# Loading adj in two-tile pieces of 512 columns, placing two sums earlier, and a new order of the first steps

## The chip, the cores and the metric

One Trainium2 chip, one core. The metric is the device time of one execution in microseconds (us), as the median of the runs. Engines: TensorE (PE), VectorE (DVE), ScalarE (ACT), GpSimd (POOL) and SyncE (SP), which issues the DMAs.

## The reference

Inputs are x (4096 x 128, float32), adj (4096 x 4096, float32, entries 0 or 1), weights W0, W1, Wg (128 x 128) and biases. Two blocks, each with a layer norm in front and the input added behind:

```
h = relu(layernorm(x))
for W, b in ((W0, b0), (W1, b1)):          # graph attention, twice
    A = softmax(where(adj > 0, h @ h.T / sqrt(128), -9e15))
    A = 0.5 * A + 0.5 * I                  # the first nf rows of A: the identity
    h = relu(A @ (h @ W.T + b))
x = x + h
h = relu(layernorm(x))                     # graph convolution
a = adj + I;  a = a * rsqrt(rowsum(a))[:, None] * rsqrt(rowsum(a))[None, :]
out = x + (a @ h) @ Wg.T + bg
```

nf is the number of entries other than zero in column 0 of adj.

## The kernel before

The 4096 rows are eight blocks (NB) of 512 rows (BW), 32 tiles of 128 rows, 16 units of two tiles. The scores h @ h.T are symmetric, so the two attention layers walk the list SEQ: for block b the units u from 2b to 15, 72 units in all. Scores are made for a unit of 256 x 512, each as three products of a high and a low part (float32r). ACT takes the exponential, DVE multiplies by the transposed adj (the mask), PE adds exp times features into pAcc (mix). A unit off the diagonal (it is in PAIR) is used a second time: PE turns the exponentials (turn_exp), DVE masks them with the mirror part of adj (mask_turned), and PE makes the sums of another block (mix_turned), which DVE adds up (keep_first_part) and closes with a small stand-in term (make_rest). The entries of REST_AT say behind which unit (b, v), v = u - 2b, each make_rest stands; rest_ready counts them. The sums lie in the places that later pieces of adj overwrite.

adj comes in during the first attention layer only. The list LOADS holds the pieces in order: ("rows", b, tt, c, wide) is one tile of 128 rows and wide x 512 columns, ("cols", b, u, c, 2) is two tiles of 128 rows and 512 columns. SP loads a piece into one of three places (CHUNKS = 3), ACT casts it to 8 bits with a row sum (cast_adj), and SP turns it into adjT with a transposing DMA (turn_adj). SP's queue runs turn_adj(k), then load_adj(k + 3), and so on; turn_adj waits for the cast, and place_free makes it wait for the place too. X_AFTER puts loads of x behind certain pieces. NEEDS[g] says how many pieces must have landed for unit g. casts_at is a table worked out beforehand that puts the casts behind the exponentials on ACT's queue, by a pace (PACE, LEAD), at most three a unit, and not before the places in HELD are due (may_cast). Before unit 1 all pieces are one tile by 512 columns and have places of their own (BEGIN = 8; the fourth of each four is chunk_last).

At the start PE turns the three weights and the first 512 rows of h; ACT casts four pieces, copies the weights out and makes the high part of x (high_of_x); DVE makes the low parts (W0T_low, low_of_x, W1T_low); PE then runs the first scores and the first feature products (make_feat), which wait for both low weights. ACT loads its function table ahead of its first activation.

The second attention layer and the graph convolution (L1424, L1425) read adjT from the chip's own memory; the change doesn't touch them.

Of the kernel before, what the change touches and what calls it, by code (L numbers as in the profile page):

```python
# [5 lines left out]
ALU = mybir.AluOpType  # L6
ACT = mybir.ActivationFunctionType
AX_X = mybir.AxisListType.X
F32 = mybir.dt.float32
# [5 lines left out]
P = 128  # L15
# [8 lines left out]
def build(nc, x, adj, W0, b0, W1, b1, Wg, bg, out):  # L24
# [5 lines left out]
    RT = BW // P  # L30
    UNITS = NJ // 2
    CC = 1024
    CHUNKS, NATS = 3, 4
# [13 lines left out]
    with ExitStack() as ctx:  # L47
        base = -(-nc.sbuf_base // 32) * 32
        at = {"next": base}
        SIZE = {F32: 4, F32R: 4, U8: 1, U16: 2, I32: 4}  # L50

        def place(name, shape, dt, offset=None):
            n = SIZE[dt]
            for s in shape[1:]:
                n *= s
            n = -(-n // 32) * 32
            if offset is None:
                offset = at["next"]
                at["next"] += n
            return nc.alloc_sbuf_tensor_at(name, list(shape), dt, offset=offset), offset, offset + n  # L60
# [9 lines left out]
        ones, _, _ = place("ones", [P, P], F32)  # L70
# [16 lines left out]
        largest, _, _ = place("largest", [P, 1], F32)  # L87
# [8 lines left out]
        W1T_high, _, o = place("W1T_high", [P, P], F32R, offset=o)  # L96
        W1T_low, _, o = place("W1T_low", [P, P], F32R, offset=o)
# [59 lines left out]
        def bank(name, shape):  # L157
            return ctx.enter_context(nc.psum_tensor(name, shape, F32))
# [4 lines left out]
        pMisc = bank("pMisc", [P, BW])  # L163

        def sem(name):
            return ctx.enter_context(nc.semaphore(name))
# [5 lines left out]
        zeroed, consts_ready, node_ready = sem("zeroed"), sem("consts_ready"), sem("node_ready")  # L172
        x_stats_made, x_means_made, x_var_ready = sem("x_stats_made"), sem("x_means_made"), sem("x_var_ready")
        x_rstd_ready, h_ready, h_ready_late = sem("x_rstd_ready"), sem("h_ready"), sem("h_ready_late")
        w_turned, w_high_ready, w_low_ready = sem("w_turned"), sem("w_high_ready"), sem("w_low_ready")
# [79 lines left out]
        LOADS, NEEDS = [], []  # L255
        for b, u in SEQ:
            if u % 4 == 0 or u == 2 * b or (b == 0 and u in (2, 6)):
                wide = 2 if u % 4 == 0 and (b > 0 or u >= 8) else 1
                LOADS += [("rows", b, tt, u // 2, wide) for tt in range(RT)]
            NEEDS.append(len(LOADS))  # L260
            if u >= 2 * b + 2:
                LOADS.append(("cols", b, u, b, 2))
# [2 lines left out]
        STEP_LOADS = [min(k for k, load in enumerate(LOADS) if load[1] == b) for b in range(NB)]  # L265


        REST_AT = {(1, 4): 1, (2, 4): 2, (2, 5): 3, (3, 4): 4, (4, 4): 5, (5, 4): 6}

        def unit_at(b, v):  # L270
            return SEQ.index((b, 2 * b + v))

        HELD = [(STEP_LOADS[2], unit_at(0, UNITS - 1)), (STEP_LOADS[5], unit_at(4, 0)), (STEP_LOADS[7], unit_at(6, 0))]
        HELD += [(k, unit_at(*[bv for bv, r in REST_AT.items() if r == (b if kind == "rows" else 6)][0]))
                 for k, (kind, b, at, c, wide) in enumerate(LOADS)
                 if (kind == "rows" and 0 < b < NB - 2 and c + wide == NB) or (kind, b) == ("cols", 6)]

        def may_cast(k, g):

            return all(kk + min(CHUNKS, NATS) > k or at + 3 <= g for kk, at in HELD)  # L280

        PACE, LEAD, MOST, FIRST_CASTS = 2.95, 10.0, 3, 2
        casts_at, spent, k = [], 0.0, 0
# [10 lines left out]
        def load_tiles(k):  # L294

            kind, b, at, _, _ = LOADS[k]
            return (RT * b + at,) if kind == "rows" else (2 * at, 2 * at + 1)

        def chunk_of(k):

            if k < BEGIN:
                rows = chunk_last[:, :] if k % RT == RT - 1 else chunk[:, k % RT, :]
                return rows[:, k // RT * BW:(k // RT + 1) * BW]
            return chunk[:, (k - BEGIN) % CHUNKS, 0:LOADS[k][4] * BW]

        def nat_of(k):
            if k < BEGIN:
                return nat_first[:, k % RT, k // RT * BW:(k // RT + 1) * BW]
            return nat[:, k % NATS, 0:LOADS[k][4] * BW]

        def has_loaded(eng, k):
            if k < BEGIN:
                eng.wait_ge(first_loaded[k], 16)
            else:
                eng.wait_ge(chunk_loaded[(k - BEGIN) % CHUNKS], 16 * ((k - BEGIN) // CHUNKS + 1))

        def has_landed(eng, k):
            if k < BEGIN:
                eng.wait_ge(first_landed[k], 16)
            else:  # L320
                eng.wait_ge(landed[k % NATS], 16 * ((k - BEGIN) // NATS + 1))
# [100 lines left out]
        def _(sp):  # L422
# [12 lines left out]
            def place_free(k):  # L435

                kind, b, at, c, wide = LOADS[k]
                if (kind, b, at) == ("cols", 0, 12):
                    sp.wait_ge(h_turned, 5)
                if k == STEP_LOADS[2]:  # L440
                    sp.wait_ge(h_turned, GROUPS)
                    sp.wait_ge(feat_ready[0], GROUPS)
                    sp.wait_ge(rows_ready, 1)
                    for kk in range(BEGIN):
                        sp.wait_ge(first_landed[kk], 16)
                if kind == "rows" and 0 < b < NB - 2 and c + wide == NB:
                    sp.wait_ge(rest_ready, b)
                if k == STEP_LOADS[5]:
                    sp.wait_ge(turned_used[0], 2 * PAIRS_BEFORE[4])
                if (kind, b) == ("cols", 6):  # L450
                    sp.wait_ge(rest_ready, 6)
                if k == STEP_LOADS[7]:
                    sp.wait_ge(part_kept[0], PAIRS_BEFORE[6])
# [81 lines left out]
            b = NB - 1  # L535
# [91 lines left out]
        def _(act):  # L627
# [3 lines left out]
            def cast_adj(k):  # L631
                kind, b, at, c, wide = LOADS[k]
                has_loaded(act, k)
                if k >= BEGIN + NATS:
                    has_landed(act, k - NATS)
                if kind == "rows":
                    t, = load_tiles(k)
                    nc.scalar.activation(nat_of(k), chunk_of(k), ACT.Copy, accum_out=deg_part[:, t, c:c + 1]).then_inc(cast_done, 1)  # L638
                else:
                    to = nat_of(k).rearrange("p (n a j) -> p a n j", n=2, a=2)  # L640
                    rows = chunk_of(k).rearrange("p (a n j) -> p a n j", n=2, a=2)
                    for a, t in enumerate(load_tiles(k)):
                        last = nc.scalar.activation(to[:, a, :, :], rows[:, a, :, :], ACT.Copy, accum_out=deg_part[:, t, c:c + 1])  # L643
                    last.then_inc(cast_done, 1)

            def high_of_x(grp):
                act.wait_ge(h_turned, grp + 1)
                nc.scalar.activation(high[:, grp * BW:(grp + 1) * BW], turn_bank(grp), ACT.Relu).then_inc(high_ready, 1)

            act.wait_ge(deg_zeroed, 1)  # L650
            for k in range(RT):
                cast_adj(k)
            act.wait_ge(w_turned, 3)
            nc.scalar.activation(W0T_high[:, :], pMisc[:, 0:P], ACT.Copy).then_inc(w_high_ready, 1)
            nc.scalar.activation(W1T_high[:, :], pMisc[:, P:2 * P], ACT.Copy).then_inc(w_high_ready, 1)
            nc.scalar.activation(WgT[:, :], pMisc[:, 2 * P:3 * P], ACT.Copy).then_inc(w_high_ready, 1)
            high_of_x(0)

            def high_of_h1(b):
                act.wait_ge(h1_turned, b + 1)  # L660
# [88 lines left out]
        def _(dve):  # L749
# [14 lines left out]
            def x_normal(grp):  # L764
                dve.wait_ge(x_rstd_ready, grp + 1)
                for t in range(RT * grp, RT * (grp + 1)):
                    last = nc.vector.tensor_scalar(h_in[:, t, :], x_in[:, t, :], x_mv[:, t, 0:1], x_rstd[:, t:t + 1],
                                                   ALU.subtract, ALU.mult)
                last.then_inc(h_ready, 1)

            def low_of_x(grp):
                cols = slice(grp * BW, (grp + 1) * BW)
                dve.wait_ge(high_ready, grp + 1)
                nc.vector.scalar_tensor_tensor(out=low[:, cols], in0=turn_bank(grp), scalar=0.0,  # L774
                                               in1=high[:, cols].bitcast(F32), op0=ALU.max,
                                               op1=ALU.subtract).then_inc(low_ready, 1)
# [26 lines left out]
            def prepare_at(u):  # L803
# [12 lines left out]

            x_variances(0)
            x_normal(0)
            dve.wait_ge(w_high_ready, 3)
            nc.vector.tensor_tensor(W0T_low[:, :], pMisc[:, 0:P], W0T_high[:, :].bitcast(F32), ALU.subtract)\  # L820
                .then_inc(w_low_ready, 1)
            low_of_x(0)
            x_variances(1)
            x_normal(1)
            nc.vector.tensor_tensor(W1T_low[:, :], pMisc[:, P:2 * P], W1T_high[:, :].bitcast(F32), ALU.subtract)\
                .then_inc(w_low_ready, 1)
            x_variances(2)
            dve.wait_ge(bias_loaded, 32)
            dve.wait_ge(feat_ones, 1)
# [241 lines left out]
            def first():  # L1071
                for g, (b, u) in enumerate(SEQ):
# [20 lines left out]
                    if b == 0 and u % 2 == 0 and EARLY <= u // 2 + 2 < GROUPS:  # L1093
                        x_variances(u // 2 + 2)
                    if (b, v) in REST_AT:
                        make_rest(REST_AT[b, v])

# [424 lines left out]
```

## Time and profile before

| | us |
|---|---|
| median of 3 runs | 953.93 (947.97, 953.93, 954.39) |
| the profiled execution | 954.42 |
| its span | 952.5 |
| PE busy | 927.1 (97%) |
| DVE busy | 576.7 (61%) |
| ACT busy | 403.2 (42%) |
| POOL busy | 63.5 (7%) |

The span is the time from the first to the last recorded instruction of the profiled execution; the 1.9 us around it belong to the measured time as well. Busy time is the sum over an engine's instructions; matmuls overlap in the pipeline, so PE's is no measure of its peak. A line such as L1317 is a line of the kernel's file.

### The profile page before, as it was taken

To read this page: it belongs to the slowest core of one execution; us is meant where nothing else is said; L and a number is where in the kernel's file an instruction comes from. 1 tells how busy PE (TensorE), PEld (TensorE's weight loads), DVE (VectorE), ACT (ScalarE), POOL (GpSimd) and SP (SyncE) were. 2 spreads that over 40 slices of the span, in tenths; PEclk is the share of its full clock that TensorE was granted. 3 is DMA by queue.
4 is the path that set the end of the run, shared out by engine and by line. 5 is a ranking of instruction groups with operands and counts; after the bars stand their busy time and mean duration, and the time that the engine had idled before them with its cause. 6 is when DMAs were issued, how large, how long until landed. Compare 5 with 4: busy or idle time off the path is not lost.

```text
span 952.5 us, 16937 instructions
## 1 busy us (share of the span) xinstructions
PE 927.1 (97%) x6710; PEld 855.4 (90%) x6710; DVE 576.7 (61%) x1153; ACT 403.2 (42%) x721; POOL 63.5 (7%) x65
## 2 busy tenths in 40 slices
PE   5999999999999999999999999999999999899998
PEld 4889999999899999989999999999999999788886
DVE  4556565566466556676555665665766677945543
ACT  3556565565565556421111211211212122586664
POOL 2233300000000000004100000000000000000000
PEclk9999999999999999999999999999999999999999
DMA  7899999997999989500000000000000001301000
GB/s 182 193 241 256 216 234 235 227 211 193 225 220 231 235 177 229 136 7 2 1 4 12 12 2 1 12 12 12 12 1 12 23 12 34 111 12 34 14 21 24
DMA packets 110995, 95.94 MB, mean 101 GB/s; under 512 B 73280, under 2 KB 84288, under 8 KB 110912
## 3 DMA queue, kind: packets, MB, share of 16 engines
q1 hardware_dynamic: 110400, 94.60, 41.4%
q8 instruction: 55, 0.90, 0.4%
q14 instruction: 28, 0.23, 0.1%
q0 software_dynamic: 80, 0.02, 0.1%
q10 hardware_dynamic: 432, 0.20, 0.1%
HBM read 73.81 MB, written 4.19 MB: 82 GB/s over the span
## 4 chain that ended last, share of the span: by engine, by line
PE 87%; DMA 6%; DVE 2%; issue 2%; ACT 1%; SPq 1%; ACTq 0%; DVEq 0%
PE pAcc L1317 25%; PE pMisc L1400 19%; PE pTurn L1387 9%; PE pS L1229 6%; PE pS L1231 6%; PE pS L1230 6%; PE pS L1425 6%; PE pS L1424 6%; DMA chunk<-in_adj_dram 5%; DMA chunk_last<-in_adj_dram 1%; SPq L464 1%; PE pMisc L1409 1%; DVE mixed L871 0%; DVE prob L1060 0%; ACT nat L643 0%
## 5 line engine op out<-in xcount | busy, mean ns | idle before, releaser
L672 ACT ACTIVATE prob<-pS 128x1024 f32<-128x1024 f32 x144 | 147.3, 1023 | 403.9 <-PE pTurn L1387 353.8
L1317 PE MATMUL pAcc<-feat,prob 128*128 128x129 f32 x2304 | 283.6, 276 | 2.6 <-DVE prob L1060 2.4
L1317 PEld LDWEIGHTS pAcc<-feat,prob 128*128 128x128 f32 x2304 | 268.7, 192 | 9.9 <-DVE prob L1060 9.6
L1060 DVE TENSOR_TENSOR prob<-prob,adjT 128x1024 f32<-128x1024 f32 x144 | 176.7, 1227 | 82.9 <-ACT prob L672 56.7
L1387 PE MATMUL pTurn<-ident,prob 128*128 128x128 f32 x896 | 134.6, 273 | 3.4 <-ACT prob L672 3.4
L1229 PE MATMUL pS<-high 128*128 128x512 f32 x288 | 126.5, 439 | 4.5 <-DVE low L774 4.5
L1400 PE MATMUL pMisc<-feat,turned_prob 128*128 128x129 f32 x896 | 118.4, 275 | 0.0
L1400 PEld LDWEIGHTS pMisc<-feat,turned_prob 128*128 128x128 f32 x896 | 113.1, 191 | 4.8 <-DVE tiny_row L835 0.2
L1231 PE MATMUL pS<-high,low 128*128 128x512 f32 x288 | 114.1, 396 | 0.0
L1230 PE MATMUL pS<-low,high 128*128 128x512 f32 x288 | 113.5, 394 | 0.0
L1387 PEld LDWEIGHTS pTurn<-ident,prob 128*128 128x128 f32 x896 | 105.8, 142 | 5.9 <-ACT prob L672 3.9
L1068 DVE TENSOR_TENSOR turned_prob<-pTurn,adjT 128x512 f32<-128x512 f32 x112 | 77.4, 691 | 48.3 <-PE pTurn L1387 46.8
L1424 PE MATMUL pS<-adj_wide,z_high 128*128 128x512 f32 x256 | 103.0, 402 | 2.0 <-DVE adj_wide L1197 2.0
L1425 PE MATMUL pS<-adj_wide,z_low 128*128 128x512 f32 x256 | 102.0, 398 | 0.0
L726 ACT ACTIVATE adj_wide<-adjT 128x512 fp32r<-128x512 uint8 x140 | 84.6, 628 | 40.1 <-PE pS L1425 40.1
L1068 DVE TENSOR_TENSOR spare<-pTurn,adjT 128x512 f32<-128x512 f32 x88 | 60.7, 689 | 53.4 <-PE pTurn L1387 52.4
L1400 PE MATMUL pMisc<-feat,spare 128*128 128x129 f32 x704 | 92.9, 274 | 0.0
L1400 PEld LDWEIGHTS pMisc<-feat,spare 128*128 128x128 f32 x704 | 88.8, 191 | 3.6
L638 ACT ACTIVATE nat<-chunk 128x1024 uint8<-128x1024 f32 (+1 forms) x80 | 73.9, 925 | 33.9 <-DMA chunk<-in_adj_dram 33.5
L643 ACT ACTIVATE nat<-chunk 128x512 uint8<-128x512 f32 x112 | 69.3, 621 | 33.5 <-DMA chunk<-in_adj_dram 33.4
L1197 DVE CAST adj_wide<-adjT 128x512 fp32r<-128x512 uint8 x116 | 48.9, 426 | 49.0 <-PE pS L1425 48.9
L1231 PEld LDWEIGHTS pS<-high,low 128*128 128x128 f32 x288 | 54.6, 190 | 12.7
(158 smaller groups left out, 755.5 us busy)
## 6 DMA issues: line engine op xcount, KB each, us to landing
chunk<-in_adj_dram SPq DMA_DIRECT2D x112, 512.0 KB, 5.0
chunk<-in_adj_dram SPq DMA_DIRECT2D x30, 256.0 KB, 3.4
adjT<-nat SPq DMA_TRANSPOSE x136, 4.2
x_in<-in_x_dram SPq DMA_DIRECT2D x8, 256.0 KB, 5.3
x_block<-in_x_dram SPq DMA_DIRECT2D x8, 256.0 KB, 2.7
x_scratch<-mixed SPq DMA_DIRECT2D x8, 256.0 KB, 2.2
x<-x_scratch SPq DMA_DIRECT2D x8, 256.0 KB, 5.4
out_dram<-res SPq DMA_DIRECT2D x7, 256.0 KB, 2.1
```

The costliest lines, as they stand in the source:

```text
L672: nc.scalar.activation(expo, pS[:, g % 2, :, :], ACT.Exp, scale=SCALE).then_inc(exp_ready[L], 1)
L726: nc.scalar.activation(slot(k).rearrange("p (s i) -> p s i", s=2), adj_tile(b, t), ACT.Copy).then_inc(wide_by_act, 1)
L1060: nc.vector.tensor_tensor(halves(weights), halves(expo), adj_unit(b, u), ALU.mult).then_inc(prob_ready[L], 1)
L1068: nc.vector.tensor_tensor(turned(L, b, k), pTurn[:, :].rearrange("p (c j) -> p c j", c=2), adj_unit(u // 2, 2 * b + k)[:, :, u % 2, :], AL ...
L1229: nc.tensor.matmul(dst, a_high, b_high, start=True, stop=False)
L1230: nc.tensor.matmul(dst, a_high, b_low, start=False, stop=False)
L1231: return nc.tensor.matmul(dst, a_low, b_high, start=False, stop=True)
L1317: mm = nc.tensor.matmul(pAcc[:, t // 2, (t % 2) * W:(t % 2 + 1) * W], prob[:, buf, h, t * P:(t + 1) * P], feat[:, 2 * u + h, :], start=(fi ...
L1387: mm = nc.tensor.transpose(pTurn[:, (2 * c + h) * P:(2 * c + h + 1) * P], prob[:, 0, h, (2 * k + c) * P:(2 * k + c + 1) * P], ident[:, :])
L1400: mm = nc.tensor.matmul(pMisc[:, t * W:(t + 1) * W], turned(L, b, k)[:, c, t * P:(t + 1) * P], feat[:, RT * b + 2 * k + c, :], start=(k == ...
L1424: nc.tensor.matmul(agg_bank(b), z_high[:, t, :], slot(k), start=(t == 0), stop=False)
L1425: nc.tensor.matmul(agg_bank(b), z_low[:, t, :], slot(k), start=False, stop=(t == NJ - 1)).then_inc(adj_used, 1)
```

## The change

In the list of loads, every group of four one-tile pieces of 512 columns, other than the first two groups of block 0, becomes two two-tile pieces of 512 columns. make_rest(1) moves from unit (1, 4) to unit (1, 1), make_rest(2) from (2, 4) to (2, 1), and casts into a held place may follow two units behind instead of three up to block 5. The wait for the sixth rest names the column piece by its column as well. At the start ACT runs a one-column copy of ones into largest, then three casts, the high part of x, the three weight copies, and then the fourth cast; DVE makes the low part of x, then both low weights, then the second group of x.

```
-                wide = 2 if u % 4 == 0 and (b > 0 or u >= 8) else 1
-                LOADS += [("rows", b, tt, u // 2, wide) for tt in range(RT)]
+                if (b, u) in ((0, 0), (0, 2)):
+                    LOADS += [("rows", b, tt, u // 2, 1) for tt in range(RT)]
+                elif u % 4 == 0 and (b > 0 or u >= 8):
+                    LOADS += [("rows", b, tt, u // 2, 2) for tt in range(RT)]
+                else:
+                    LOADS += [("cols", b, 2 * b + s, u // 2, 2) for s in range(2)]
...
-        REST_AT = {(1, 4): 1, (2, 4): 2, (2, 5): 3, (3, 4): 4, (4, 4): 5, (5, 4): 6}
+        REST_AT = {(1, 1): 1, (2, 1): 2, (2, 5): 3, (3, 4): 4, (4, 4): 5, (5, 4): 6}
...
-            return all(kk + min(CHUNKS, NATS) > k or at + 3 <= g for kk, at in HELD)
+            return all(kk + min(CHUNKS, NATS) > k or at + (3 if at >= unit_at(5, 0) else 2) <= g for kk, at in HELD)
...
-                if (kind, b) == ("cols", 6):
+                if (kind, b) == ("cols", 6) and c == 6:
...
+            act.wait_ge(consts_ready, 1)
+            nc.scalar.activation(largest[:, :], ones[:, 0:1], ACT.Copy)
             act.wait_ge(deg_zeroed, 1)
-            for k in range(RT):
+            for k in range(RT - 1):
                 cast_adj(k)
+            high_of_x(0)
             act.wait_ge(w_turned, 3)
             nc.scalar.activation(W0T_high[:, :], pMisc[:, 0:P], ACT.Copy).then_inc(w_high_ready, 1)
             nc.scalar.activation(W1T_high[:, :], pMisc[:, P:2 * P], ACT.Copy).then_inc(w_high_ready, 1)
             nc.scalar.activation(WgT[:, :], pMisc[:, 2 * P:3 * P], ACT.Copy).then_inc(w_high_ready, 1)
-            high_of_x(0)
+            cast_adj(RT - 1)
...
             x_normal(0)
+            low_of_x(0)
             dve.wait_ge(w_high_ready, 3)
             nc.vector.tensor_tensor(W0T_low[:, :], pMisc[:, 0:P], W0T_high[:, :].bitcast(F32), ALU.subtract)\
                 .then_inc(w_low_ready, 1)
-            low_of_x(0)
+            nc.vector.tensor_tensor(W1T_low[:, :], pMisc[:, P:2 * P], W1T_high[:, :].bitcast(F32), ALU.subtract)\
+                .then_inc(w_low_ready, 1)
             x_variances(1)
             x_normal(1)
-            nc.vector.tensor_tensor(W1T_low[:, :], pMisc[:, P:2 * P], W1T_high[:, :].bitcast(F32), ALU.subtract)\
-                .then_inc(w_low_ready, 1)
```

## Rows read from the trace of the kernel before

**Rows 1.** The page: busy time of the matmuls; the casts of two-tile pieces.
```profile
PE 927.1 (97%) x6710; PEld 855.4 (90%) x6710; DVE 576.7 (61%) x1153; ACT 403.2 (42%) x721; POOL 63.5 (7%) x65
...
L643 ACT ACTIVATE nat<-chunk 128x512 uint8<-128x512 f32 x112 | 69.3, 621 | 33.5 <-DMA chunk<-in_adj_dram 33.4
```

**Rows 2.** Waits of PE, whole span: us in total, times, longest.
```profile
PE pS L1229 <- DVE low L774: 4.5, 2, 4.0
```

**Rows 3.** Waits of PE, 40 to 415 us, and two of them in its timeline.
```profile
PE pTurn L1387 <- ACT prob L672: 3.4, 3, 1.2
PE pAcc L1317 <- DVE prob L1060: 1.3, 3, 0.6
PE pS L1229 <- DVE low L774: 0.5, 1, 0.5
...
45.30 0.66 PE L1387 MATMUL pTurn<-ident,prob 128*128 128x128 f32 x4 [1.22 <-ACT prob L672]
...
261.04 0.66 PE L1387 MATMUL pTurn<-ident,prob 128*128 128x128 f32 x4 [1.16 <-ACT prob L672]
```

**Rows 4.** Timeline of PE, the start: start us, us, instruction, idle before.
```profile
7.88 1.12 PE L1243 MATMUL pTurn<-ident,h_in 128*128 128x128 f32 x4 [0.98 <-DVE h_in L767]
12.97 0.80 PE L1229 MATMUL pS<-high 128*128 128x512 f32 x1 [3.97 <-DVE low L774]
...
14.41 0.63 PE L1229 MATMUL pS<-high 128*128 128x512 f32 x1
14.84 0.63 PE L1230 MATMUL pS<-low,high 128*128 128x512 f32 x1
...
16.81 0.47 PE L1229 MATMUL pMisc<-W0T_high,high 128*128 128x128 f32 x1 [0.91 <-DVE W1T_low L825]
...
19.43 1.07 PE L1243 MATMUL pTurn<-ident,h_in 128*128 128x128 f32 x4
...
22.01 0.53 PE L1230 MATMUL pS<-low,high 128*128 128x512 f32 x1
22.37 0.39 PE L1231 MATMUL pS<-high,low 128*128 128x512 f32 x1
```

**Rows 5.** Timeline of ACT, the start.
```profile
4.85 1.28 ACT L638 ACT_TABLE_LOAD   x1 [4.85 <-DMA chunk<-in_adj_dram]
...
10.48 0.63 ACT L638 ACTIVATE nat_first<-chunk_last 128x512 uint8<-128x512 f32 x1 [2.26 <-DMA chunk_last<-in_adj_dram]
...
11.58 0.61 ACT L648 ACTIVATE high<-pTurn 128x512 fp32r<-128x512 f32 x1
15.94 1.02 ACT L672 ACTIVATE prob<-pS 128x1024 f32<-128x1024 f32 x1 [3.74 <-PE pS L1231]
```

**Rows 6.** DMA, 24 to 60 us (three rows) and 60 to 100 (the last).
```profile
q1 hardware_dynamic: 8537, 7.08, 82.4%
...
chunk<-in_adj_dram SPq DMA_DIRECT2D x6, 512.0 KB, 5.3
chunk<-in_adj_dram SPq DMA_DIRECT2D x7, 256.0 KB, 4.8
...
q1 hardware_dynamic: 12146, 10.35, 108.1%
```

**Rows 7.** SP: a transposing DMA in its timeline; its wait between 200 and 230 us.
```profile
17.59 1.17 SPq L464 DMA_TRANSPOSE adjT<-nat_first  x1
...
SPq L447 <- DVE feat L1046: 6.3, 1, 6.3
```

**Rows 8.** Timeline of DVE around units (1, 2) and (1, 4).
```profile
134.10 1.23 DVE L1060 TENSOR_TENSOR prob<-prob,adjT 128x1024 f32<-128x1024 f32 x1 [1.64 <-PE pAcc L1317]
...
150.77 0.68 DVE L1043 TENSOR_TENSOR feat<-spare,tiny_row 128x512 f32<-128x512 f32 x1
151.37 0.16 DVE L1046 TENSOR_TENSOR feat<-part_sums,tiny_row 128x4 f32<-128x4 f32 x1
```

**Rows 9.** Timeline of DVE, the mask of unit (0, 8).
```profile
74.77 1.23 DVE L1060 TENSOR_TENSOR prob<-prob,adjT 128x1024 f32<-128x1024 f32 x1 [1.42 <-DMA adjT<-nat]
```

## The prediction

> **What bounds the kernel now.** I read the page first: TensorE (PE) is busy 97% of the span [rows 1], so an edit pays only where PE stands still or runs slowly. Then the waits of PE over the whole span, where the reader is to see how little there is to win: the first scores wait 4.0 us for the low part of x, and little else [rows 2]; the first feature products wait 0.91 us for the low part of W1 [rows 4]; inside the part that reads adj (40 to 415 us) PE waits 3.4 + 1.3 + 0.5 = 5.2 us in seven places [rows 3]. The PE timeline of the start [rows 4] shows two more things: nothing of weight runs before 12.97, and up to 22 us the matmuls of 512 columns start 0.43 us apart and last 0.63 us, after it they last 0.39 us. That is the lower of TensorE's two levels (1.2 GHz) and then the upper (2.4 GHz); the column of the granted clock says 1.00 in this stretch all the same, so I go by the durations. Last I read the queue of ScalarE (ACT) [rows 5] and the DMA figures [rows 6], because ACT runs casts and exponentials in one order, so a cast that waits for its chunk holds back the next exponential, and with it PE.
>
> **Part one, the start.** The table load costs ACT 1.28 us at 4.85, with the first chunk already landed [rows 5]. Moved ahead of that wait it goes where ACT only waits; it needs a small activation behind the memset of ones, some 0.2 us. So three casts end about 1.3 us earlier, near 7.1. The fourth tile (chunk_last) lands at 10.48 whatever ACT does [rows 5]. In the kernel before, its cast and the three weight copies stand ahead of the high part of x, which starts at 11.58. PE has turned h from 7.88 to 9.00 [rows 4], so with the new order the high part can start at 9.05: 2.53 us earlier, and the low part and the first scores with it: 12.97 becomes 10.4. Term: **2.5 us**. The weight copies then run from 9.65 to 10.3, ahead of chunk_last, so the move costs the fourth cast nothing; if that tile came sooner, they would cost it at most their 0.5 us.
>
> VectorE makes both low weights directly behind the low part of x, near 11.0, instead of W1's behind the second group's normalisation. PE wants them when the first scores are done, at 10.4 + 2.9 = 13.3. The gap of 0.91 at 16.81 goes [rows 4]. Term: **0.9 us**. What is queued behind the two subtractions is the second x group (0.6 us later than it would be, still 1 us or more ahead of before); PE wants its turn at 15.9 against 19.43 before [rows 4].
>
> The clock: PE worked at half speed for 8.3 us (12.97 to 22.2 less the gap). From 10.4 it now has no gap. If the rise moves exactly with the work, this gives nothing; if all of it ran at the upper level, half of 8.3, 4.2 us, but no row shows a start at that level. The middle is 2.1. I take **0.6 us**, near the lower end, because the pieces that units 0 to 2 need are the old ones: their casts stand behind the first exponential, which moves by 2.5 us only (15.94 to 13.4 [rows 5]), so PE can't run far ahead of them. The Trainium skill bears on this: TensorE: Matmul & The Clock Gate, under "What's actually happening", says that the default state is throttled and that activity releases it; by that a start without a gap brings the release sooner than the old one did, and with the middle value the sum would be 1.5 us larger. It also says for ScalarE (ScalarE: Activation LUTs, "What ACT_TABLE_LOAD costs") that a table load carries a drain beside its 1283 ns; the row shows 1.28 us and a cast straight behind it, and by either the high part still waits for PE's turn at 9.0.
>
> **Part two, the wide pieces.** 24 pieces of 256 KB (units 4 and 6 of row 0; first unit of rows 1, 3, 5, 7) become 12 of 512 KB: 144 loads become 132. PE, VectorE and the casts keep their work: a two-tile piece is two casts of 0.62 us [rows 1] plus the read of the sums. SyncE (SP) saves 12 transposes of 1.2 us [rows 7] and 12 loads, which lies beside other work. What counts is the loop: a load is only issued behind the transpose of the piece three before it (CHUNKS = 3), so three pieces travel per round. From 24 to 60 us a narrow load took 4.8 us to land, a wide one 5.3 [rows 6]: half the bytes for nine tenths of the time. By hand, with 5.0 to 5.3 us a landing, 1.2 a transpose and 1.5 a cast, the exponential of unit 3 comes about 3 us earlier than before, that of unit 4 some 6 to 8, and every later one of row 0 is ready 0.5 to 2.5 us ahead of a PE that has itself moved by 4 us plus the stalls gone. So the three groups of stalls at 45, 61 and 66 us go (3.5 us), and in row 2, where the narrow pieces of row 3 are loaded, that at 261 (1.16, and 0.6 at the mix behind it: 1.8 us) [rows 3]: there the exponential stood behind a cast whose chunk came late. Term: **5.2 us**.
>
> New stalls: unit 4 now casts three two-tile pieces (4.5 us) and an exponential (1.0) in a unit of about 7 us, and my hand count leaves only 0.5 to 0.8 us at units 5 and 8. I take **-1.0 us**; bounds 0 and -3.0, the latter a stall of 1.2 us, as seen at 45 us [rows 3], in two or three units.
>
> **Part three, the sums moved up.** Making the rest of block 1 costs VectorE 0.68 + 0.16 us [rows 8], now in unit (1,1). There VectorE sits idle 1.64 us ahead of the next mask, waiting for PE [rows 8]; 0.84 fits, and nobody waits for it. Without that cover it would delay the mask by 0.84, twice. It frees SP's transposes earlier: SP stood 6.3 us for block 2 [rows 7], with all loads behind it; no PE stall came of that, so it gains nothing by itself (0 to +0.3; the hold of two units instead of three takes one cast, one unit earlier). The narrower condition on row 6 names the same pieces as before. Term: **0**.
>
> **Sum.** 2.5 + 0.9 + 0.6 + 5.2 - 1.0 = 8.2 us off the profiled execution's 954.4 (span 952.5), which stands 0.5 us above the median. 953.9 - 8.2 = **945.7 us**.
>
> **Rivals.** (a) The data bind. From 60 to 100 us the SP queue's packets fill 108% of the DMA time, from 24 to 60 only 82% [rows 6], and the mask of unit 8 waited 1.4 us for its transpose [rows 9]. If that landing can't move, all that PE won before it is lost and only the 1.8 us of row 2 stay: 952.1. Against it: the free 18 to 26% of 36 us is 6 to 9 us of transfers that can be pulled ahead, about what the forecast needs. Chance 0.20, as a mixed case between 949 and 952. (b) The fourth tile sets the start. Its transpose goes out only 1.2 us earlier, since SP is free earlier but the tile still lands at 10.48. If the first mask hung on it, the start would win 1.2 instead of 4.0: 948.5. Against it: the first mask ran at 20.4, long after that landing. Chance 0.10. (c) More: the middle of the clock's gain, 1.5 more, and no new stalls, 1.0 more: 943.2. Chance 0.24. (d) Slower: ACT now stands in two-tile casts ahead of the exponential in ten places (four units of row 0, two each ahead of rows 1, 3 and 5). If both tiles' landing grows to where each costs PE over 0.9 us, it turns the sign; at 2 us each, 20 - 9.2 gives 964.7. Against it: all waits of PE in this part lie at 45 to 66 and at 261 us [rows 3], and between them, at a wide or two-tile piece nearly everywhere, is none. Chance 0.04. (e) The change does nothing here, since the wide pieces only move the wait from one cast to the next and the start is eaten by (b): 953. Chance 0.02.
>
> **How the numbers follow.** The forecast's case (943.5 to 948) has 0.40. A measurement here can tell about 1% (9.5 us, so 944.4) from no change. Faster by over 1%: case (c) and a quarter of the forecast's, 0.34. Slower by over 1%: most of (d), 0.03. The rest, 0.63, is within 1%. The range goes from 1.7 us below (c) to the end of (a): 941.5 to 952. The three runs of before lie 6.4 us apart, so the scatter of one median is part of it.
>
> **What would show it.** First scores at 10.4, feature products without a gap at 13.3, durations of 0.39 by 19 us; no PE wait over 0.5 us at units 4, 6 and 8 of row 0 nor near 253; SP no longer waiting for the rest of block 2; 132 transposes. I am wrong if PE waits for masks that wait for transposes between 25 and 70 us, or if the exponential of units 2 to 5 stands behind a cast.

## The result and the profile after

The changed kernel takes 944.74 us (median of 5 runs, 943.78 to 948.09) against 953.93 (947.97 to 956.77, 5 runs): a ratio of 0.9927, 95% interval 0.9900 to 0.9955. The ratio is an estimate of its own from all the runs, not the quotient of the two medians. It gives 7.0 us, while the medians lie 9.2 us apart. Run again beside other kernels the change came to 946.43 against 950.99: the ratio is 0.9939 (0.9915 to 0.9963), or 5.8 us, and the medians lie 4.6 us apart. So it is faster by 0.6 to 0.7%, and that is clear of its interval. Below, a gain or loss in us is worked out from the ratio, unless a median is named. The forecast was 945.7, in the range 941.5 to 952.0. The sum behind it, 8.2 us, is more than either ratio gives, and the experiments show that its terms were wrong in opposite directions.

The profiled execution after took 944.13 us, span 942.3, with PE busy for 98% of it (the busy time of the engines, as in [rows 1], and the casts of two-tile pieces, now 136 instead of 112):

```profile
PE 923.7 (98%) x6710; PEld 853.9 (91%) x6710; DVE 578.6 (61%) x1153; ACT 401.9 (43%) x722; POOL 62.2 (7%) x65
...
L647 ACT ACTIVATE nat<-chunk 128x512 uint8<-128x512 f32 x136 | 84.0, 621 | 23.4 <-DMA chunk<-in_adj_dram 23.3
```

What PE waited for over the whole span, as in [rows 2] (us in total, times, longest):

```profile
PE pS L1236 <- DVE low L781: 2.1, 2, 1.4
PE pS L1431 <- DVE adj_wide L1204: 2.0, 1, 2.0
PE pAcc L1324 <- DVE prob L1067: 1.8, 4, 0.7
```

and between 40 and 415 us, where [rows 3] held 5.2 us:

```profile
PE pAcc L1324 <- DVE prob L1067: 0.5, 1, 0.5
PE pTurn L1333 <- DVE mixed L884: 0.3, 1, 0.3
```

The seven stalls are gone. The start, PE's timeline beside [rows 4]:

```profile
7.98 1.11 PE L1250 MATMUL pTurn<-ident,h_in 128*128 128x128 f32 x4 [1.03 <-DVE h_in L774]
10.51 0.79 PE L1236 MATMUL pS<-high 128*128 128x512 f32 x1 [1.41 <-DVE low L781]
...
13.23 0.31 PE L1236 MATMUL pMisc<-W0T_high,high 128*128 128x128 f32 x1
...
15.69 1.08 PE L1250 MATMUL pTurn<-ident,h_in 128*128 128x128 f32 x4
...
18.70 0.63 PE L1238 MATMUL pS<-high,low 128*128 128x512 f32 x1
20.00 2.05 PE L1324 MATMUL pAcc<-feat,prob 128*128 128x129 f32 x16 [0.68 <-DVE prob L1067]
21.80 0.48 PE L1236 MATMUL pS<-high 128*128 128x512 f32 x1
```

First scores at 10.51 and feature products at 13.23 without a gap are as forecast. But 512 columns still take 0.63 us at 18.70, where the forecast had 0.39 by 19 us, and the first mix waits for its mask. ScalarE beside [rows 5]: the table load lies in free time, the high part stands ahead of the fourth tile:

```profile
2.16 1.28 ACT L655 ACT_TABLE_LOAD   x1 [2.16 <-issue]
...
9.13 0.60 ACT L652 ACTIVATE high<-pTurn 128x512 fp32r<-128x512 f32 x1 [0.71 <-PE pTurn L1250]
...
10.43 0.63 ACT L642 ACTIVATE nat_first<-chunk_last 128x512 uint8<-128x512 f32 x1 [0.19 <-DMA chunk_last<-in_adj_dram]
```

VectorE's timeline says what the first mask stood behind: the statistics of the third x group, whose DMA lands only now.

```profile
16.62 0.87 DVE L761 BATCH_NORM_STATS2 x_stats<-x_in 128x6 f32<-128x128 f32 x4 [1.77 <-DMA x_in<-in_x_dram]
...
18.12 0.69 DVE L788 TENSOR_TENSOR feat<-pMisc,bias 128x512 f32<-128x512 f32 x1
18.73 1.22 DVE L1067 TENSOR_TENSOR prob<-prob,adjT 128x1024 f32<-128x1024 f32 x1
```

The DMA from 24 to 60 us, beside [rows 6]: nothing but wide pieces, and the queue is now full here too. A landing takes 5.5 us instead of 5.3 for 512 KB.

```profile
q1 hardware_dynamic: 10400, 8.75, 103.9%
...
chunk<-in_adj_dram SPq DMA_DIRECT2D x12, 512.0 KB, 5.5
```

To see where the time came from I laid the start of each mix of the first attention layer beside the same mix before (PE's timelines). The lead over the kernel before, in us:

| mix of unit | before | after | lead |
|---|---|---|---|
| (0,0) | 22.60 | 20.00 | 2.60 |
| (0,2) | 31.37 | 28.88 | 2.49 |
| (0,3) | 38.48 | 36.94 | 1.54 |
| (0,4) | 46.76 | 43.26 | 3.50 |
| (0,7) | 70.19 | 63.82 | 6.37 |
| (0,13) | 110.51 | 104.49 | 6.02 |
| (2,13) | 254.33 | 247.82 | 6.51 |
| (2,14) | 262.30 | 253.66 | 8.64 |
| (3,15) | 321.97 | 313.23 | 8.74 |
| (0,0), second layer | 436.56 | 427.50 | 9.06 |
| (7,14), second layer | 813.52 | 804.46 | 9.06 |

From there to the end the lead grows to 10.2 (the spans). That last part is chance: behind the pause at the change to the graph convolution TensorE's granted clock fell in the profile of before (first row, the mean of 10 us) and not in that of after, whose clock is 1.00 in every such stretch:

```profile
820.00:830.00 10.00, 9.07 (x32) 7.26 (x33) 9.01 (x33) 5.86 (x11) 1.11 (x1) 0.83 0.77 235
```

0.83 means about a third of these 10 us at 1.2 instead of 2.4 GHz, worth 1.7 us by itself; the lead grew by 1.1. A single pair of profiles (9.1 us up to there) overstates the change, then, against the 7.0 and 5.8 us of the ratios.

### The profile page after: what moved, and what is told of

Same layout as the page of the kernel before. It is cut to its first block, busy times and chain, and to the rows that moved or that the text cites. A ratio compares the mean times of both kernels' runs of the same rounds, so it can differ in the third digit from the quotient of the medians.

```text
span 942.3 us, 16896 instructions
## 1 busy us (share of the span) xinstructions
PE 923.7 (98%) x6710; PEld 853.9 (91%) x6710; DVE 578.6 (61%) x1153; ACT 401.9 (43%) x722; POOL 62.2 (7%) x65
## 4 chain that ended last, share of the span: by engine, by line
PE 94%; DVE 2%; DMA 1%; issue 1%; ACT 1%; POOL 0%; SPq 0%; DVEq 0%; POOLq 0%
PE pAcc L1324 26%; PE pMisc L1407 21%; PE pTurn L1394 10%; PE pS L1236 7%; PE pS L1238 7%; PE pS L1237 7%; PE pS L1432 6%; PE pS L1431 6%; DMA chunk<-in_adj_dram 1%; PE pMisc L1416 1%; DVE mixed L878 0%; DMA x_in<-in_x_dram 0%; DVE prob L1067 0%; PE pMisc L1333 0%; ACT nat L647 0%
## 5 line engine op out<-in xcount | busy, mean ns | idle before, releaser
L647 ACT ACTIVATE nat<-chunk 128x512 uint8<-128x512 f32 x136 | 84.0, 621 | 23.4 <-DMA chunk<-in_adj_dram 23.3
L642 ACT ACTIVATE nat<-chunk 128x1024 uint8<-128x1024 f32 x56 | 58.8, 1052 | 14.1 <-DMA chunk<-in_adj_dram 13.9
```

## The experiments

Twelve kernels were run, in three groups of four, each group beside the kernel before. Ratios are to before, with 95% intervals.

| kernel | what it has | median us (runs) | ratio |
|---|---|---|---|
| before | | 952.21 (28) | |
| start_only | new first steps | 951.47 (12) | 1.0007 (0.9990 to 1.0023) |
| wide_only | two-tile pieces | 946.27 (6) | 0.9942 (0.9920 to 0.9964) |
| rest_only | sums earlier, shorter hold | 949.45 (12) | 0.9971 (0.9948 to 0.9994) |
| split_loads | changed, those pieces in two DMAs | 946.28 (10) | 0.9939 (0.9917 to 0.9961) |
| before | | 951.54 (29) | |
| feat_first | changed, first features kept earlier | 943.77 (6) | 0.9908 (0.9881 to 0.9936) |
| no_start | changed, first steps as before | 946.78 (12) | 0.9944 (0.9922 to 0.9965) |
| narrow_row0 | changed, row 0 in one-tile pieces | 947.85 (12) | 0.9961 (0.9936 to 0.9986) |
| rest_at_only | sums earlier only | 949.08 (12) | 0.9967 (0.9948 to 0.9985) |
| before | | 950.99 (14) | |
| changed_again | the changed kernel | 946.43 (8) | 0.9939 (0.9915 to 0.9963) |
| mask_first | changed, x statistics behind the first mask | 943.75 (7) | 0.9926 (0.9898 to 0.9953) |
| mask_first_x_early | the same, x load earlier | 943.57 (6) | 0.9919 (0.9893 to 0.9946) |
| narrow_odd_rows | changed, rows 1, 3, 5, 7 in one-tile pieces | 944.56 (6) | 0.9925 (0.9901 to 0.9950) |

And from the timelines of PE, one trace each, the start of three mixes and two intervals (us). Units (0,1) to (0,7) take 38.1 when PE never waits; (2,13) to (2,14) 5.83.

| trace | (0,0) | (0,1) | (0,7) | (0,1) to (0,7) | (2,13) to (2,14) |
|---|---|---|---|---|---|
| before | 22.60 | 27.25 | 70.19 | 42.9 | 7.97 |
| start_only | 20.20 | 24.95 | 65.54 | 40.6 | 7.72 |
| rest_only | 20.96 | 27.25 | 66.77 | 39.5 | 5.93 |
| rest_at_only | 21.02 | 27.46 | 67.77 | 40.3 | 5.84 |
| narrow_row0 | 21.00 | 28.57 | 66.73 | 38.2 | 5.83 |
| wide_only | 21.32 | 26.07 | 64.19 | 38.1 | 5.83 |
| no_start | 21.28 | 28.00 | 66.14 | 38.1 | 5.83 |
| split_loads | 20.49 | 26.87 | 65.00 | 38.1 | 5.83 |
| narrow_odd_rows | 20.53 | 26.93 | 65.06 | 38.1 | 5.84 |
| changed (two traces) | 20.00, 20.11 | 24.75, 24.87 | 63.82, 63.55 | 39.1, 38.7 | 5.84, 5.83 |
| feat_first | 19.55 | 24.30 | 62.91 | 38.6 | 5.84 |
| mask_first | 19.29 | 24.21 | 62.34 | 38.1 | 5.83 |
| mask_first_x_early | 17.95 | 23.71 | 62.11 | 38.4 | 5.84 |

### start_only: the first steps alone

```
+            act.wait_ge(consts_ready, 1)
+            nc.scalar.activation(largest[:, :], ones[:, 0:1], ACT.Copy)
...
+            high_of_x(0)      # ahead of the weight copies and the fourth cast
...
+            low_of_x(0)       # ahead of both low weights, these ahead of x_variances(1)
```

> The kernel before with the new order of the first steps alone (table load, high part of x ahead of the fourth cast, both low weights early). Theory A (the parts add up): the mix of unit 0 starts 2.5 us earlier, the chain of loads moves with the first exponential by the same 2.5 us, the stalls at units 4, 6 and 8 and at 261 us stay, and the whole is 2.5 us shorter. Rival B (the start is only worth something when the pieces are wide): the narrow pieces set the time of unit 4, and under 1 us is left at the end of row 0.

Nothing measurable is won (1.0007). The reason is in a trace of another kernel that has the old first steps, rest_only. Its ScalarE timeline:

```profile
7.91 0.63 ACT L638 ACTIVATE nat_first<-chunk_last 128x512 uint8<-128x512 f32 x1
...
9.01 0.61 ACT L648 ACTIVATE high<-pTurn 128x512 fp32r<-128x512 f32 x1
```

Here the fourth tile had landed by 7.91 (10.48 in [rows 5]), and the old order makes the high part at 9.01, right behind PE's turn, as the new order does. The first scores start at 10.40 in rest_only, at 10.26 in rest_at_only and at 10.53 in no_start, all with the old order. In the fourth such trace, wide_only, it is 10.44. The 2.5 us that I counted is the price of a late landing, which only the profile of before had, out of the five traces with the old first steps. (With the new ones one trace of nine had it: the changed kernel's own, where the tile was there at 10.43 and ScalarE waited 0.19 us for it.) The other term of the start, 0.9 us for the low part of W1, does recur, but is swallowed, as the last group of experiments shows. start_only, waits of PE from 200 to 265 us: the stall that stood at 261 us is there, now near 257.

```profile
PE pTurn L1390 <- ACT prob L675: 0.9, 1, 0.9
PE pAcc L1320 <- DVE prob L1063: 0.6, 1, 0.6
```

### wide_only and rest_only

```
-                wide = 2 if u % 4 == 0 and (b > 0 or u >= 8) else 1
-                LOADS += [("rows", b, tt, u // 2, wide) for tt in range(RT)]
+                (as in the change)
```

> The kernel before with the two-tile pieces alone. Theory A: the mixes of row 0 gain 3.5 to 4 us between units 3 and 7, those around 261 us another 1.8 to 2.6, in all 5.5 to 6.5 us. Rival B (the earlier start and the earlier sums are needed for it): under 4 us.

```
-        REST_AT = {(1, 4): 1, (2, 4): 2, ...
+        REST_AT = {(1, 1): 1, (2, 1): 2, ...
-            return all(... or at + 3 <= g for kk, at in HELD)
+            return all(... or at + (3 if at >= unit_at(5, 0) else 2) <= g for kk, at in HELD)
```

> The kernel before with the two sums placed earlier and the holds shortened, nothing else. Theory A: no PE stall goes, since SyncE's 6.3 us wait for block 2 had ended before any mask was late; 0 us, but the wait itself falls to under 1 us. Rival C: that wait of 6.3 us at 211 to 222 us pushes the loads behind it back until the stall at 261 us; then that stall (1.8 us and what stands beside it, 2.5 us in all) goes here too.

The wide pieces alone give 5.5 us, most of the whole. The earlier sums alone give 2.8 us, where I had counted nothing, and the stall goes, as rival C has it (5.93 us from (2,13) to (2,14)). The wait of SyncE and what it costs in DMA time, first the kernel before (its wait is in [rows 7]), 200 to 230 and 230 to 262 us (PE, PEld, DVE, ACT and POOL busy, granted clock, DMA share, GB/s):

```profile
200.00:230.00 30.00, 30.00 (x231) 28.06 (x230) 19.69 (x35) 17.06 (x34) 0.00 (x0) 1.00 0.78 182
230.00:262.00 32.00, 30.42 (x237) 28.46 (x236) 15.62 (x27) 17.25 (x37) 0.00 (x0) 1.00 0.94 228
```

then rest_only:

```profile
200.00:230.00 30.00, 30.00 (x231) 28.02 (x230) 18.96 (x35) 17.77 (x36) 0.00 (x0) 1.00 0.98 215
230.00:262.00 32.00, 32.00 (x249) 30.29 (x249) 17.38 (x29) 19.07 (x42) 0.00 (x0) 1.00 0.91 211
```

While SyncE stands for block 2, the DMA engines run at 0.78 instead of 0.98. What wasn't loaded then has to be loaded behind it, and PE pays for it 40 us after the standstill: 30.42 of 32.00 us busy against 32.00. Not every standstill costs: between 360 and 420 us SyncE stands 7.1 and then 4.3 us in both traces, with few loads left, and PE's waits up to 415 us show nothing of it.

### rest_at_only: which of the two edits

```
-        REST_AT = {(1, 4): 1, (2, 4): 2, ...
+        REST_AT = {(1, 1): 1, (2, 1): 2, ...
```

> The kernel before with the two sums placed earlier, but the hold of three units kept. Theory C (SyncE's standstill of 6.3 us for block 2 leaves a backlog that reaches PE at 261 us): as with both edits, 2.5 us shorter than before, and no wait of SyncE for block 2. Rival H (it is the shorter hold, one more cast in unit (2,5), that helps): no gain, the stall at 261 us stays.

0.9967 against 0.9971: the place of the sums is what counts, and the shorter hold adds nothing that shows.

### narrow_odd_rows: two causes for one stall

```
+                elif b > 0:
+                    LOADS += [("rows", b, tt, u // 2, 1) for tt in range(RT)]
```

> The changed kernel with one-tile pieces at the first units of rows 1, 3, 5 and 7. Theory K (the stall at 261 us needed both the narrow pieces and SyncE's standstill, and either edit removes it): no stall there, within 1 us of the changed kernel. Rival A (the round of narrow pieces alone makes it): the stall near 253 us is back, 2 us or more slower.

0.9925, within the interval of the changed kernel, and no stall: theory K. wide_only keeps SyncE's wait for block 2, and has no stall either:

```profile
SPq L451 <- DVE feat L1050: 6.5, 1, 6.5
```

So the stall at 261 us needs narrow pieces and the standstill together, and each edit removes it alone. The parts can't be added: 5.5 + 2.8 counts it (2.1 us) twice.

### narrow_row0 and split_loads: what the wide pieces of row 0 are worth

```
+                elif b == 0:
+                    LOADS += [("rows", b, tt, u // 2, 1) for tt in range(RT)]
```

> The changed kernel with one-tile pieces at units 4 and 6 of row 0 only. Theory A (the round of three pieces sets the pace there): stalls come back at units 4 to 8 of row 0, with PE waiting for the exponential or the mask by 2.5 to 4 us in all; 948 us. Rival G (the stalls of row 0 were the late start of that one trace, and the wide pieces pay only in row 2): under 1 us slower.

```
+                elif halved(k):       # the 12 new pieces
+                    for a in range(2):
+                        sp.dma_start(chunk_of(k)[:, a * BW:(a + 1) * BW],
+                                     adj_pairs[at, :, a, c * BW:(c + 1) * BW]).then_inc(done, 16)
```

> The changed kernel, but each of the 12 new two-tile pieces is loaded by two DMAs of 256 KB into the same place; the casts, the transposes and the number of pieces on their way stay. Theory A (what binds is the round: three pieces on their way, a load issued only behind the transpose three pieces back; bytes per round decide): as the changed kernel within 1 us. Rival D (small DMAs are slow by themselves, in transfer or in issue at 0.6 us each): PE's stalls at units 4 to 6 of row 0 or near 253 us come back in part, 2 us or more of the gain lost.

In split_loads each of the 12 new pieces comes by two DMAs of half the size, with the bytes of a round kept. Row 0 runs without a wait of PE (38.1 us) and the ratio is that of the changed kernel run again (0.9939 both). So small DMAs are not the matter, and rival D is out. What is left is theory A, the round of three pieces. One thing goes with it in every run: half as many pieces also need half as many transposes on SyncE. No run separates the two, but in the profile of before SyncE itself waited 12.1 us for casts between 24 and 60 us, so its own issuing didn't fill its time.

With narrow pieces in row 0 the median is 947.85, ratio 0.9961 against 0.9927 and 0.9939 in the other groups: 2.1 to 3.2 us of the gain are missing, the size that theory A has, though the intervals overlap. The trace doesn't show the stalls that theory A expected: (0,1) to (0,7) takes 38.2. It started late, with unit 1 at 28.57, and the narrow chain keeps up with a PE that is late. So this run settles nothing between theory A and rival G. The other traces do more: with narrow pieces and PE earlier, (0,1) to (0,7) takes 1.4 to 4.8 us more than the 38.1. Among the traces with the new first steps the two with narrow pieces reach (0,7) at 65.5 and 66.7 us, the seven with wide ones between 62.1 and 65.1; with the old first steps it is 66.8 to 70.2 (three) against 64.2 and 66.1. How much a single run loses depends on its start.

### feat_first, no_start, mask_first, mask_first_x_early: what bounds the start

```
             keep_feat(0, 0)
+            x_variances(2)        # was ahead of it
```

> The changed kernel with VectorE's first kept features ahead of the statistics of the third x group, which it waits for at 14.8 to 17.9 us in every trace so far. Theory E (the landing of that x group, at 16.6 to 17.9 us, sets the first mask, and so swallows what the earlier first scores and the clock gain): the first mix starts between 17 and 19.3 us instead of 20.0 to 20.5, its wait falls under 0.5 us, and the whole is 1 to 2.5 us shorter than the changed kernel. Rival F (the transposed fourth tile comes no sooner, or unit 1 waits instead): the mask itself then waits for a DMA, and nothing is won.

0.9908, the best ratio of all, 1.8 us below the changed kernel's 0.9927 (another group); the intervals overlap. Its trace misses both signs of theory E: the first mix starts at 19.55, not by 19.3, and waits 2.50 us for its mask, not under 0.5. The first features now come ahead of the statistics, but the first mask still stands behind them (18.27), so the edit did half of what theory E asked.

```
-            high_of_x(0)          # ahead of the fourth cast: back behind it, and so on
```

> The changed kernel with the first steps in the old order: two-tile pieces and earlier sums only. Theory E: the first mix comes at 20.5 to 22.6 us as in the kernels before, and the whole is at most 1 us slower than the changed kernel. Rival A (parts add up as read from the one trace): 2.5 us slower.

0.9944 against 0.9927 and 0.9939: 0.5 to 1.6 us slower, about theory E's bound of 1 us, and not separable from nothing. The first mix comes at 21.28, as theory E has it.

```
                 if u == 0:
+                    x_variances(2)
                     x_normal(2)
```

> The changed kernel with the statistics of the third x group behind the first mask, so that neither the first kept features nor that mask wait for the group's landing. Theory E: the mask of unit 0 comes when its four tiles have landed, 16 to 17 us, the first mix starts at 17.5 to 19.3 us by TensorE's level, PE's wait ahead of it is under 1 us, and the median is 1 to 3 us below the changed kernel. Rival F (the next thing in line, the fourth tile's landing or unit 1's exponential, takes the wait over): first mix at 19.5 or later, no gain.

```
-        X_AFTER = {3: 2, 7: 3, ...
+        X_AFTER = {1: 2, 7: 3, ...
```

> The same with the third x group's load issued behind the second transpose of adj instead of the fourth, about 3.5 us earlier. Theory E: the first mix is as in the kernel with the mask first, since nothing there waits for the group any more; within 1 us of it. Rival J (the 256 KB ahead of the pieces 6 and 7 push the chain of adj back by 1 us or more, which unit 2 feels): 1 us slower than it.

In mask_first the mask starts at 16.80, PE works from 15 to 20 us without a pause, still at the lower level, and the first mix starts at 19.29 with no wait. In mask_first_x_early the mask comes no sooner, but PE is at the upper level, and the mix starts at 17.95. VectorE's timeline shows what is next in line, the fourth tile's transpose:

```profile
16.68 1.22 DVE L1067 TENSOR_TENSOR prob<-prob,adjT 128x1024 f32<-128x1024 f32 x1 [1.03 <-DMA adjT<-nat_first]
```

So theory E names the right wait, and its traces gain 1.2 to 1.4 us at (0,7) on changed_again. By time, 943.75 and 943.57 stand beside 946.43 for the changed kernel in the same group, ratios 0.9926 and 0.9919 beside 0.9939: 1.2 and 1.9 us, inside the intervals. So the time confirms neither the size nor that there is a gain. Rival J is not seen.

### changed_again

> The changed kernel once more, beside the others of this group and the kernel before: about 0.993 of before. Its own trace should again show the statistics of the third x group waiting for its landing (16.6 to 17.9 us) ahead of the first mask.

Its VectorE timeline shows the wait again:

```profile
16.73 0.87 DVE L761 BATCH_NORM_STATS2 x_stats<-x_in 128x6 f32<-128x128 f32 x4 [2.56 <-DMA x_in<-in_x_dram]
```

The statistics of that group start at 16.6 to 17.9 us in all eleven traces that keep them ahead of the first features, before's included.

## Why the prediction was right, and where it was wrong

**The time** (945.7 against 944.74) is right, the direction too; the sum of 8.2 us is 1.2 to 2.4 us more than the two ratios give. That it came so near is partly luck: the start was priced too high, and what the other edits bring too low.

**The start, 2.5 + 0.9 us: wrong as a gain.** PE's first steps moved so (12.97 to 10.51, forecast 10.4, the gap gone), but I priced them from one execution in which the fourth tile landed late, and I followed the first scores, not the first mask. The step that failed was the assumption that nothing else stood ahead of the first mix. I named rival (b), the fourth tile; what stood there was the third x group's landing, on VectorE's queue, which I had followed only to the second group. Alone the start is worth nothing that can be measured; with the rest it is 0.5 to 1.6 us by the ratios, in overlapping intervals.

**The clock, 0.6 us: not seen.** In the changed kernel the rise came between 18.7 and 20.0 us (the mix at 20.00 lasts 2.05 us) after a start 2.5 us earlier, where before it came at 22.0 to 22.4 [rows 4]: it moved with the work, and gave nothing by itself. What I couldn't see from one trace is how much the rise moves from one execution to the next. Six traces have these very first steps up to the first mix. In three (changed, changed_again, start_only) the rise came between 18.4 and 20.0 us, in the other three (split_loads, narrow_row0, narrow_odd_rows) between 13.1 and 14.4, judged by the durations. The early rise wasn't worth anything either: PE then waited 3.5 to 4.5 us for the first mask, the mix behind that wait was at the lower level again (3.3 to 3.8 us), and unit 1 came at 26.9 to 28.6 us instead of 24.8 to 25.0. Where the x group was out of the way or the wait was shorter (mask_first_x_early 1.27 us, feat_first 2.50), the level held. The Trainium skill's rule that activity releases the throttle (TensorE: Matmul & The Clock Gate, "What's actually happening") agrees with this as far as it goes: every rise stands behind work and each of these falls behind a wait. But the start without a gap did not bring the rise sooner by rule: rest_only, which has the gap of 0.91 us, was at the upper level by 14.4, 4.0 us behind its first scores, the changed kernel 8.2 us or more behind them. rest_only, timeline of PE and the windows 15 to 25 us (PE busy, granted clock, DMA share, GB/s):

```profile
17.26 0.40 PE L1231 MATMUL pS<-high,low 128*128 128x512 f32 x1
20.96 3.58 PE L1317 MATMUL pAcc<-feat,prob 128*128 128x129 f32 x16 [3.30 <-DVE prob L1060]
```

```profile
15.00:20.00 5.00, 2.66 (x18) 1.00 0.85 236
20.00:25.00 5.00, 4.04 (x19) 0.66 0.76 179
```

Upper level at 17.26 (0.40 us for 512 columns), a wait of 3.30, and the mix at the lower level, 3.58 instead of 2.05. PE paid twice for running ahead. The drain that the Trainium skill (ScalarE: Activation LUTs, "What ACT_TABLE_LOAD costs") puts beside a table load doesn't show behind this one: the load ends at 3.44, the small copy starts at 3.46, and ScalarE then waits for the first chunk until 5.0.

**The wide pieces, 5.2 us, and the new stalls, -1.0 us: right in cause, the net too small.** By the runs of wide_only both together are worth 5.5 us, by no_start 5.3, where the two terms come to 4.2. In the pair of traces the lead grows by 3.9 us between units (0,2) and (0,7), a loss of 0.95 at (0,3) taken off, and by 2.1 at (2,14). So the stalls that went were worth 4.8 + 2.1 = 6.9 us there, while I had priced them by PE's listed waits (5.2 us): around each stall the mixes come later by more than the wait that is listed (7.97 - 5.83 = 2.1 us at (2,14), waits of 1.16 and 0.6). That a round of three pieces is the cause fits all traces; split_loads excludes the number of DMAs. What the one trace hid is that the row 0 part varies with the start: (0,1) to (0,7) took 4.8 us more than an unbroken run in before's trace, 1.4 to 2.5 more in three others with narrow pieces, and nothing more in narrow_row0's.

Of the new stalls, 0.95 us at (0,3) in this trace and 0.6 in changed_again's (none in wide_only, no_start and split_loads), the size was right and the place wrong: it is not at units 4, 5 or 8, where I counted casts, but ahead of them, where ScalarE stood in a cast whose chunk had not landed, with the high part of x and the exponential of unit 3 behind it. ScalarE, then PE:

```profile
30.18 0.63 ACT L647 ACTIVATE nat<-chunk 128x512 uint8<-128x512 f32 x1 [3.28 <-DMA chunk<-in_adj_dram]
31.42 0.57 ACT L652 ACTIVATE high<-pS 128x512 fp32r<-128x512 f32 x1
```

```profile
32.86 0.47 PE L1236 MATMUL pS<-high 128*128 128x512 f32 x1 [0.70 <-DVE low L781]
```

An exponential of units 2 to 5 behind a cast was one of my signs of being wrong. It is there (31.89), but PE waited for the low part, not for it, and lost under 1 us. Another 0.35 us of lead goes by (0,13), where the profile lists no wait. The other signs are as forecast: 132 transposes, no wait of PE over 0.5 us between 40 and 415 us, none of SyncE for block 2.

**The sums moved up, 0 us: wrong.** Their cover on VectorE held (no wait of PE there), but "no PE stall came of that" was false: the 6.3 us of SyncE came back as the stall at 261 us, some 40 us on, as rest_only and rest_at_only show. Alone they bring 2.8 to 3.1 us. In the change they bring nothing that shows beyond the wide pieces, which remove the same stall (no_start 0.9944, wide_only 0.9942). So this miss hardly touched the time. Added up: no_start, which has all but the start, gains 5.3 us where my terms come to 4.2; the start adds 0.5 to 1.6 where I had 4.0. The two misses have opposite signs.

**The rivals.** (a), the data bind, is not seen: the queue went from 82.4% to 103.9% between 24 and 60 us, as the forecast needed. (b) was near the truth of the start, with another landing. Of (d), ScalarE in casts that wait for their chunks, only the 0.95 us at (0,3) appeared. (c) and (e) did not happen.

**What stays open.** How the few tenths of a per cent between the variants of the start are shared out: their intervals overlap. What narrow pieces in row 0 cost (2.1 to 3.2 us) rests on the times alone, and the intervals overlap. Each cause read from a timeline rests on one trace of each kernel, two of the changed one.

## What to carry to other kernels

Before pricing an edit at the start, follow every engine's queue to the first instruction of weight, and ask of each landing whether it repeats in other executions: a wait of 2.5 us in one trace may be the luck of one DMA. A standstill of the queue that issues loads is not free just because TensorE doesn't wait beside it: here its price came 40 us later, so compare the DMA share beside it with the stretch behind it. In a loop with a fixed number of pieces under way, look at the bytes per piece before the number of DMAs; and two edits that remove the same stall must not be added.

## What the runs showed of the hardware

The scatter of this kernel goes in part with TensorE's granted clock. Each run has a mean clock beside its time: of the 29 runs of before in the second group the five at 0.994 or less took 955.7 to 958.8 us, the 24 at 0.995 or more 948.8 to 954.3. narrow_row0 ran at 953.5 to 955.7 with 0.988 to 0.990 (three runs) and at 945.5 to 948.8 otherwise. Two places are seen in the profiles. One is the first rise, which with the same first steps came at 13.1 to 14.4 us in three executions and at 18.4 to 20.0 in three others. The other is behind the 2.0 us pause at the change of stage: eight of the fourteen profiles have matmuls of 512 columns at 0.63 us for about 3 us there, six have none, with the same code in the stage. The granted clock of the profile says 1.00 up to PE's first rise, when durations show the lower level (0.63 us for 512 columns), so there the durations have to be read. And the landing of one and the same early DMA, the fourth tile, moved between under 7.9 and 10.5 us from one execution to the next.
